# Attention output normalised in rows, one batch later, with the reciprocals spread through DRAM

## The chip, the cores and the metric

One core of a Trainium2 chip runs the kernel as one program. The metric is device time in microseconds, the median of several runs; lower is better.

## The reference

Inputs are `x` (32 batches of 128 x 512), a context of the same shape that serves as keys and values, a router of two experts and the weights of a feed-forward layer with 2048 hidden units. Cut to what matters:

```python
x = x + xattn(layernorm(x), ctx, ctx)     # 8 heads of 16 rows each, 512 queries and keys
#   qk  = einsum('bdm,bdn->bmn', qh, kh) / 4
#   ret = einsum('bmn,bcn->bcm', softmax(qk), vh)       # (32, 128, 512)
x = x + ffn(layernorm(x))                 # each of the 4096 rows goes to the likelier of 2 experts
#   h = x @ w_fc[e].T ; a = square(where(h >= 0, h, h / 2)) ; out = a @ w_proj[e].T * top_weight
```

A batch's attention output has its 128 rows (8 heads x 16 features) on partitions and the 512 queries in the free dimension. The denominator of the softmax belongs to a head and a query: within a row it differs from column to column, and 16 rows share it.

## The kernel before

The program has two parts. The first, which the change touches, walks over the 32 batches: attention, residual, statistics, the choice of the expert, and a scatter of the 128 finished rows into a sorted buffer `sorted_rows` in DRAM. Beside it the weights are transposed and split for the second part, the feed-forward layer over the sorted rows, which starts when the last batch has been scattered.

All engines have their instruction streams written out by hand. `iterations` runs `it` from -3 to NB, and in iteration `it` different batches are at different stages: inputs and their statistics for batch it + 3, stacking of keys and queries for it + 2, scores for it + 1 and it + 2, exponentials and products for `it`, and normalisation, residual, statistics and routing for it - 1. An iteration has eight steps `s` of four positions `j`.

At each position PE makes one score matmul (L913) into one of four `v_bank`s for DVE, which takes its row maximum (L1187), and one matmul of shifted scores (L928) into one of three `a_bank`s for ACT, which takes the exponential into `probs` (L741). Once per step PE makes a product of values and probabilities for four heads (L942) into `o_bank`; `PRODUCT_AT` (L273) says ahead of which position. The stationary operand `vt` holds 16 value rows and 16 rows of ones per head, so `o_bank` has, for each of four heads, 16 rows of unnormalised output and 16 equal rows with the denominators. The four heads of a half batch g are accumulated over four steps, then ACT copies the bank to `o_sb[:, g]` (`o_evac`, L819, in steps 3 and 7).

The extra work of a step goes through the same banks: `V_MORE` (L271) says at which position DVE gets an extra bank, `A_MORE` (L272) the same for ACT (weight transposes in steps 1 and 3, the context's transpose in step 5, the count of routed rows in step 6). For DVE these are:

- steps 6 and 0: PE transposes `o_sb[:, g]` (four 128x128 transposes, L900), so that the queries lie on partitions; DVE's `norm` takes the reciprocal of the denominators (L1176) and multiplies by it (L1178) into `o_norm`;
- step 2: PE transposes `o_norm` back (L981), and `residual` adds `x_res` into `row` (L1196);
- step 4: the maxima are transposed for the shift (L986).

After the residual follow on DVE the row statistics (L1202, L1206), the router's difference (L1211) and the choice (L1219); PE counts (L964), ACT copies the ranks (L769), POOL computes places (`place`, L650 to L665) and scatters the rows (L701). Ahead of that POOL has, in order: values of the half 1 (`values`, L630), the power and bias of the input statistics (L622 to L675), one weight split (L640, L642), the low part of the keys (L682), the power of the row statistics, the low part of the queries (L690, behind a wait for the router's difference), values of half 0, the second weight split. SP issues all plain DMAs: inputs (L432, L439), the residual's load (L491), the weight stores and loads (L525, L528), the stacking of keys and queries (L460, L465, L467) and of the shifts (L483). ACT issues none. In steps 2 and 3 ACT also rounds keys (L797), forms and rounds queries (L790, L802).

From step 4 of iteration NB - 2 on there are no more scores, and the exponentials use two further banks.

Of the kernel before, what the change touches and what calls it, by code (L numbers as in the profile page):

```python
# [22 lines left out]
def build_program(nc, x, ctx, w_router, w_fc, w_proj, out):  # L23
# [38 lines left out]

    up_t = nc.dram_tensor("up_t", (NE, HB, P, 2 * KC * P), F32, kind="Internal").ap()
# [14 lines left out]
    with ExitStack() as outer:  # L78
# [46 lines left out]
        o_norm = sb("o_norm", [P, NCH, D], F32)  # L125
        rsum = sb("rsum", [P, NCH, GH], F32)
# [90 lines left out]
        rsum_done = [sem("rsum_done0"), sem("rsum_done1")]  # L217
# [34 lines left out]
        def iterations(emit):  # L252

            for it in range(-3, NB + 1):
                emit(it, it % RING)
# [36 lines left out]
        def v_exists(it, s, j):  # L292
            return has(score_unit(it, s, j)[0]) if j < MORE else has(it + {0: -1, 2: -1, 4: 1, 6: 0}[s])

        def a_exists(it, s, j):
            return has(quad(it, s)[0]) if j < MORE else has(it + {1: 0, 3: 0, 5: 3, 6: -1}[s])

        def filled(order, exists, it, place):
# [4 lines left out]
            return sum(exists(t, *entry) for t in range(-3, NB + 1) for n, entry in enumerate(order)  # L303
# [14 lines left out]
        DRAIN_V = [(t, *entry) for t in range(NB - 2, NB + 1) for entry in V_ORDER  # L318
                   if drained(t, entry[0]) and v_exists(t, *entry)]
        DRAIN_A = [(t, *entry) for t in range(NB - 2, NB + 1) for entry in A_ORDER  # L320
# [4 lines left out]
        def v_slot(it, s, j):  # L325
# [5 lines left out]
            return v_bank[n % len(v_bank)], filled(V_ORDER, v_exists, it, n - len(v_bank) + 1)  # L331
# [88 lines left out]
        def _(sp):  # L420
# [26 lines left out]
            def step(it, r):  # L447
# [151 lines left out]
        def _(pool):  # L599
# [26 lines left out]
            def values(it, b, g, slot):  # L626
# [4 lines left out]
                    vt[:, g, :, :, 0:DH],  # L631
# [12 lines left out]

            def place(it, b, slot_r):


                pool.wait_ge(a_read, a_through(it, 6, MORE))
# [18 lines left out]
            def step(it, r):  # L667
                b, last = it + 3, (r + 2) % RING
# [15 lines left out]
                if has(it - 1):  # L684
                    power(row[:, last, M + 1:M + 2], row[:, last, M + 1:M + 2], ve2, mv2_done, ve2_done, rstd2_done, it - 1)
                if has(b):
                    pool.wait_ge(q_hi_done, b + 1)
                    if has(it - 1):
                        pool.wait_ge(ldiff_done, it)
                    pool.tensor_tensor(qparts[:, LO, :], qf[:, :], qparts[:, HI, :].bitcast(F32),  # L690
                                       ALU.subtract).then_inc(q_lo_done, 1)
                if has(it + 1):
# [3 lines left out]
                if has(it - 1):  # L696

                    place(it, it - 1, last)
                    pool.wait_ge(slot_done, it)
                    pool.wait_ge(row_done, 2 * it)  # L700
# [6 lines left out]
            for it in range(-2, NB + 1):  # L707
                step(it, it % RING)
# [18 lines left out]
        def _(sc):  # L727
# [16 lines left out]
            def step(it, r):  # L744
# [7 lines left out]
                for s in range(NQ):  # L752
                    if s == 2 and has(b):
                        key_parts(it, b)
                    if s == 3 and has(b):
                        query_parts(it, b)
                    exps(it, s, range(1))
                    if s == 1 and has(it):
                        take_weights(it, s)
                    if s == 2 and has(b):  # L760
                        queries(it, b)
# [3 lines left out]
                    if s == 6 and has(it - 1):  # L765

                        sc.wait_ge(a_filled, a_through(it, s, MORE))
                        wait(sc, count_done, it - 1)
                        nc.scalar.activation(ranks[:, :], a_slot(it, s, MORE)[0][:, 0:2],  # L769
# [664 lines left out]
```

## Time and profile before

| what | value |
| --- | --- |
| median of 3 runs | 1609.73 us (1609.28 to 1612.34) |
| the profiled execution | 1607.03 us |
| its span, first to last instruction | 1605.3 us |
| busy share of the span: PE, DVE, ACT, POOL | 96%, 63%, 58%, 27% |
| last scatter of a batch is issued at | 812.5 us |

The page divides the span into 40 slices and gives each engine's busy share in tenths. DVE stands at 9 in the slices 4 to 19 and at 1 to 3 from the 22nd on, ACT at 8 in most of the first stretch and at 2 to 3 in the second, PE at 9 nearly throughout. Ends of matmuls are modelled, so PE's share is not its peak. The granted TensorE clock is at full speed in all but one slice (0.7, between the two parts). In the views, "idle before" is the time for which an engine stood still ahead of an instruction, and the arrow names what ended it.

### The profile page before, as it was taken

The numbers are of one execution on the slowest core, as the hardware profiler recorded it, in microseconds if no ns is written. First come the engines' busy times: TensorE is split into PE (matmuls) and PEld (weight loads), VectorE is DVE, ScalarE is ACT, GpSimd is POOL, SyncE is SP. The second block draws the span as 40 slices with busy tenths as digits, with TensorE's granted clock in tenths as the row PEclk, the third lists the DMA queues.
The fourth block names the chain that finished last, engine by engine and source line by source line (L and its number), as shares of the span: only waits on it lengthen the run. The fifth ranks groups of instructions, "written<-read, shape, count | busy, mean of one in ns | idle before, by whom it ended". The sixth has DMA issues, their size and how long they took to land. (4 is left out here: it accounts for less than half of the span.)

```text
span 1605.3 us, 25174 instructions
## 1 busy us (share of the span) xinstructions
PE 1542.0 (96%) x8340; PEld 948.3 (59%) x8340; DVE 1009.3 (63%) x1887; ACT 930.8 (58%) x1752; POOL 437.1 (27%) x817
## 2 busy tenths in 40 slices
PE   5999999999999999999859999999999999999997
PEld 2444444444444444444338777888888888888885
DVE  7899999999999999999332133232333323233322
ACT  2789888888888888888823233333333333333332
POOL 4354555555455455454310010010101001010100
PEclk9999999999999999999979999999999999999999
DMA  4455554555665665674247766666666666666640
GB/s 152 148 170 177 188 189 159 199 186 190 226 209 177 215 214 180 207 232 129 87 158 291 290 225 210 205 210 210 210 210 201 218 186 208 211 210 184 215 136 27
DMA packets 156943, 306.93 MB, mean 191 GB/s; under 512 B 12240, under 2 KB 49104, under 8 KB 156048
## 3 DMA queue, kind: packets, MB, share of 16 engines
q1 hardware_dynamic: 151536, 288.21, 55.6%
q0 software_dynamic: 5280, 17.11, 2.7%
q8 instruction: 69, 1.13, 0.3%
q14 instruction: 58, 0.48, 0.1%
HBM read 202.18 MB, written 50.92 MB: 158 GB/s over the span
## 5 line engine op out<-in xcount | busy, mean ns | idle before, releaser
L1187 DVE TENSOR_REDUCE maxes<-v_bank 128x1 f32<-128x512 f32 x1024 | 633.8, 676 | 6.8 <-PE v_bank L913 5.4
L741 ACT ACTIVATE probs<-a_bank 128x512 f32<-128x512 f32 x1007 | 535.0, 605 | 92.7 <-PE a_bank L928 87.5
L913 PE MATMUL v_bank<-kst,qst 64*128 64x512 f32 x1024 | 403.2, 472 | 13.3 <-DMA qst<-pad_row 9.0
L928 PE MATMUL a_bank<-qst,kst 64*128 64x512 f32 x1007 | 370.8, 449 | 6.5 <-ACT probs L741 6.4
L928 PEld LDWEIGHTS a_bank<-qst,kst 64*128 64x128 f32 x1007 | 168.6, 185 | 288.2 <-ACT probs L741 187.9
L1337 DVE TENSOR_TENSOR leaky<-v_bank,half_h 128x512 f32<-128x512 f32 x132 | 91.3, 692 | 335.3 <-ACT half_h L847 335.3
L847 ACT ACTIVATE half_h<-v_bank 128x512 f32<-128x512 f32 x132 | 79.2, 600 | 379.8 <-PE v_bank L1074 333.8
L942 PE MATMUL o_bank<-probs,vt 128*32 128x512 f32 x2048 | 273.6, 606 | 5.7 <-ACT probs L741 5.0
L718 POOL DMA_INDIRECT out<-rows_in x33 | 34.7, 1051 | 748.1 <-DVE rows_in L1361 742.6
L1095 PE MATMUL a_bank<-w_buf,act_t 128*128 128x512 f32 x864 | 223.4, 397 | 0.0
L913 PEld LDWEIGHTS v_bank<-kst,qst 64*128 64x128 f32 x1024 | 176.3, 189 | 33.6 <-DVE maxes L1187 17.3
L1074 PE MATMUL v_bank<-f_even,w_buf 128*128 128x512 f32 x768 | 189.3, 396 | 0.0
L1095 PEld LDWEIGHTS a_bank<-w_buf,act_t 128*128 128x128 f32 x864 | 160.9, 188 | 38.1
L1348 DVE TENSOR_TENSOR act_t<-act,act_t 128x512 fp32r<-128x512 f32 x112 | 77.4, 691 | 144.3 <-ACT act_t L865 144.3
L1074 PEld LDWEIGHTS v_bank<-f_even,w_buf 128*128 128x128 f32 x768 | 144.3, 188 | 35.0
L1074 PE MATMUL v_bank<-f_single,w_buf 128*128 128x512 f32 x576 | 142.3, 396 | 0.0
L854 ACT ACTIVATE act<-leaky 128x512 f32<-128x512 f32 x132 | 83.4, 632 | 100.3 <-DVE leaky L1337 100.3
L1074 PEld LDWEIGHTS v_bank<-f_single,w_buf 128*128 128x128 f32 x576 | 108.2, 188 | 26.3
L642 POOL TENSOR_TENSOR w_parts<-w_raw,w_parts 128x512 fp32r<-128x512 f32 x64 | 82.1, 1283 | 5.3
L942 PEld LDWEIGHTS o_bank<-probs,vt 128*32 128x32 f32 x2048 | 41.3, 108 | 69.4 <-ACT probs L741 37.6
L865 ACT ACTIVATE act_t<-act 128x512 fp32r<-128x512 f32 x112 | 70.7, 632 | 3.5
L1095 PE MATMUL v_bank<-w_buf,act_t 128*128 128x512 f32 x240 | 69.3, 397 | 0.0
(133 smaller groups left out, 1478.2 us busy)
## 6 DMA issues: line engine op xcount, KB each, us to landing
w_buf<-up_t SPq DMA_DIRECT2D x120, 512.0 KB, 4.3
w_buf<-down_t SPq DMA_DIRECT2D x120, 512.0 KB, 4.2
kst<-kparts SPq DMA_DIRECT2D x96, 256.0 KB, 5.1
qst<-qparts SPq DMA_DIRECT2D x96, 256.0 KB
up_t<-w_parts SPq DMA_DIRECT2D x32, 512.0 KB, 3.9
down_t<-w_parts SPq DMA_DIRECT2D x32, 512.0 KB, 4.4
w_buf<-up_t SPq DMA_DIRECT2D x6, 2048.0 KB, 11.7
w_buf<-down_t SPq DMA_DIRECT2D x6, 2048.0 KB, 10.3
```

What stands on the lines that cost most here:

```text
L642: pool.tensor_tensor(w_parts[w][:, LO, :, :], w_raw[w][:, :, :], w_parts[w][:, HI, :, :].bitcast(F32), ALU.subtract).then_inc(w_split[w], 1)
L741: nc.scalar.activation(probs[:, q % 4, j, :], a_slot(it, s, j)[0][:, :], ACT.Exp, scale=SCALE).then_inc(a_read, 1)
L847: nc.scalar.activation(half_h[:, u % 2, :], t_slot(entry)[0][:, :], ACT.Copy, scale=0.5).then_inc(half_done, 1)
L854: nc.scalar.activation(act[:, u % 2, :], leaky[:, u % 2, :], ACT.Square).then_inc(act_done, 1)
L913: nc.tensor.matmul(bank[:, :], qst[top:top + HALF, slot, hp, c * P:(c + 1) * P], kst[top:top + HALF, slot, hp, :], start=True, stop=True). ...
L928: nc.tensor.matmul(bank[:, :], kst[top:top + HALF, slot, hp, c * P:(c + 1) * P], qst[top:top + HALF, slot, hp, :], start=True, stop=True). ...
L942: last = nc.tensor.matmul(o_bank[32 * hh:32 * hh + 32, :], vt[:, g, 2 * c + hh % 2, hh // 2, :], probs[:, q % 4, hh, :], start=(c == 0), s ...
L1074: last = nc.tensor.matmul(bank[:, :], weights[:, n % STREAM, w, k, :], features(q)[:, a, k, :], start=(k == 0 and (w, a) == (HI, HI)), sto ...
L1095: last = nc.tensor.matmul(y_bank[tile % len(y_bank)][:, :], act_t[:, u % ACTS, a, t * P:(t + 1) * P], weights[:, n % STREAM, w, :], start= ...
L1187: nc.vector.reduce_max(maxes[:, score_slot(r, s), n:n + 1], v_slot(it, s, j)[0][:, :], AX.X).then_inc(v_read, 1)
L1337: nc.vector.tensor_tensor(leaky[:, u % 2, :], t_slot(entry)[0][:, :], half_h[:, u % 2, :], ALU.max).then_inc(t_read, 1)
L1348: nc.vector.tensor_tensor(act_t[:, u % ACTS, LO, :], act[:, u % 2, :], act_t[:, u % ACTS, HI, :].bitcast(F32), ALU.subtract).then_inc(a_lo ...
```

## The change

Normalisation no longer turns the output around. The ones of `vt` are interleaved with the values, so that in `o_sb` the even rows are output and the odd rows denominators. ACT issues DMAs that copy the even rows of a half batch into `row` and one denominator row per head into `o_den` (128 x 32). DVE takes the reciprocals of both halves in one instruction; ACT stores them to `rec_rows` in DRAM (8 x 512) and loads them back, each head's row repeated for 16 partitions, into `o_scale` (128 x 512). POOL multiplies `row` by `o_scale` and adds `x_res`. The row statistics, the choice, the count, the placing and the scatter of a batch run in the iteration after that, so the loop has one iteration more. The orders of the extra banks, the products' positions and POOL's and ACT's streams are changed with it.

```diff
-            for it in range(-3, NB + 1):
+            for it in range(-3, NB + 2):
-        V_MORE = {0: 1, 2: 4, 4: 3, 6: 0}
-        A_MORE = {1: 1, 3: 4, 5: 1, 6: 2}
-        PRODUCT_AT = (3, 4, 3, 3, 2, 1, 2, 2)
+        V_MORE = {4: 3}
+        A_MORE = {1: 1, 3: 4, 5: 1, 7: 4}
+        PRODUCT_AT = (4, 4, 4, 3, 3, 4, 3, 2)
...
-            return v_bank[n % len(v_bank)], filled(V_ORDER, v_exists, it, n - len(v_bank) + 1)
+            return v_bank[(it * len(V_ORDER) + n) % len(v_bank)], filled(V_ORDER, v_exists, it, n - len(v_bank) + 1)
...
@@ SP
-                    if it > 0:
-                        sp.wait_ge(v_read, v_through(it, 2, MORE))
-                    sp.dma_start(x_res[:, :], x[it]).then_inc(res_loaded, 16)
                     store_weights(it, 1)
+                if has(it - 1):
+                    wait(sp, summed, it - 1)
+                    sp.dma_start(x_res[:, :], x[it - 1]).then_inc(res_loaded, 16)
...
@@ POOL
-                    vt[:, g, :, :, 0:DH],
+                    vt[:, g, :, :, 0:2 * DH:2],
...
+            def scale_rows(b, slot_r):
+                pool.wait_ge(scale_loaded, 16 * (b + 1))
+                pool.wait_ge(o_sent[0], 32 * (b + 1))
+                pool.wait_ge(o_sent[1], 32 * (b + 1))
+                pool.tensor_tensor(row[:, slot_r, 0:M], row[:, slot_r, 0:M], o_scale[:, :], ALU.mult).then_inc(scaled, 1)
+                pool.wait_ge(scaled, b + 1)
+                pool.wait_ge(res_loaded, 16 * (b + 1))
+                pool.tensor_tensor(row[:, slot_r, 0:M], row[:, slot_r, 0:M], x_res[:, :], ALU.add).then_inc(summed, 1)
...
-                if has(it - 1):
-                    power(row[:, last, M + 1:M + 2], ..., it - 1)
                 if has(b):
                     pool.wait_ge(q_hi_done, b + 1)
-                    if has(it - 1):
-                        pool.wait_ge(ldiff_done, it)
                     pool.tensor_tensor(qparts[:, LO, :], qf[:, :], qparts[:, HI, :].bitcast(F32),
                                        ALU.subtract).then_inc(q_lo_done, 1)
+                if has(it - 2):
+                    scale_rows(it - 2, last)
+                if has(it):
+                    split_weights(it, 1)
+                if has(it - 2):
+                    power(row[:, last, M + 1:M + 2], ..., it - 2)
+                    pool.wait_ge(ldiff_done, it - 1)
                 if has(it + 1):
                     values(it, it + 1, 0, (r + 1) % RING)
-                if has(it):
-                    split_weights(it, 1)
...
@@ ACT
                     if s == 2 and has(b):
-                        key_parts(it, b)
+                        queries(it, b)
...
                     exps(it, s, range(1))
+                    if s == 0 and has(it - 1):
+                        send(it - 1, 1)
...
                     if s == 2 and has(b):
-                        queries(it, b)
+                        key_parts(it, b)
+                    if s == 5 and has(it - 1):
+                        store_reciprocals(it - 1)
+                    if s == 6 and has(it - 1):
+                        spread_reciprocals(it - 1)
+                    if s == 7 and has(it):
+                        send(it, 0)
...
+            def send(b, g):
+                half = slice(g * HALF, (g + 1) * HALF)
+                sc.wait_ge(o_moved[g], b + 1)
+                wait(sc, rec_stored, 16 * b)
+                if b >= RING:
+                    sc.wait_ge(scattered, 16 * (b - RING + 1))
+                nc.scalar.dma_start(o_den[half, :], o_sb[1:P:32, g, :]).then_inc(o_sent[g], 16)
+                nc.scalar.dma_start(row[half, b % RING, 0:M], o_sb[0:P:2, g, :]).then_inc(o_sent[g], 16)
+            def store_reciprocals(b):
+                sc.wait_ge(rec_done, b + 1)
+                wait(sc, scale_loaded, 16 * b)
+                nc.scalar.dma_start(rec_rows.rearrange("h (k n) -> (h k) n", n=H * NCH),
+                                    o_den[:, :]).then_inc(rec_stored, 16)
+            def spread_reciprocals(b):
+                sc.wait_ge(rec_stored, 16 * (b + 1))
+                wait(sc, scaled, b)
+                nc.scalar.dma_start(o_scale[:, :], rec_rows.unsqueeze(1).to_broadcast([H, DH, M])).then_inc(scale_loaded, 16)
...
@@ PE: the transposes of o_sb (steps 0 and 6) and of o_norm (step 2) go; the count moves from step 6 to step 7
...
@@ DVE: norm and residual go; input_moments moves from (0, 1) to (0, 3), the row's
@@ statistics, moments, difference and choice from (3, 1) ... (4, 3) to (5, 1) ... (6, 4)
+            def reciprocals(b):
+                dve.wait_ge(o_sent[0], 32 * (b + 1))
+                dve.wait_ge(o_sent[1], 32 * (b + 1))
+                nc.vector.reciprocal(o_den[:, :], o_den[:, :]).then_inc(rec_done, 1)
...
             def row_stats(it, b, r):
-                dve.wait_ge(v_read, v_through(it, 2, MORE))
+                dve.wait_ge(summed, b + 1)
...
+                        if (s, j) == (4, 0) and has(it - 1):
+                            reciprocals(it - 1)
```

ACT's copy of the ranks moves from step 6 to the end of step 7 in the same way, and `o_evac` now waits for the sends of the batch before instead of for the transposes.

## Rows read from the trace of the kernel before

**Rows 1.** One line's instructions in the loop: count, ns minimum/median/maximum, first and last start.

```profile
L1142 DVE BATCH_NORM_STATS2 stats<-x_in x27: 682/683/686, 97.9 to 713.3; 128x6 f32<-128x512 f32 x27
```

**Rows 2.** Windows, the loop: length, busy of PE, PEld, DVE, ACT, POOL, clock, DMA.

```profile
97.90:713.30 615.40, 609.43 (x4032) 261.47 (x4031) 611.45 (x1197) 540.72 (x1067) 318.98 (x624) 1.00 0.59 194
```

**Rows 3.** Groups by line, DVE, loop: count, busy us, mean ns, idle before.

```profile
L1187 DVE TENSOR_REDUCE maxes<-v_bank 128x1 f32<-128x512 f32 x833 | 515.6, 676 | 1.3 <-PE v_bank L913 0.2
...
L1176 DVE RECIPROCAL rsum<-v_bank 128x16 f32<-128x16 f32 x52 | 12.6, 242 | 0.0
```

**Rows 4.** Groups by line, ACT, loop.

```profile
L741 ACT ACTIVATE probs<-a_bank 128x512 f32<-128x512 f32 x833 | 441.8, 605 | 68.4 <-PE a_bank L928 63.9
```

**Rows 5.** Timeline, DVE, one batch: start, us, instruction.

```profile
414.14 0.68 DVE L1196 TENSOR_TENSOR row<-v_bank,x_res 128x512 f32<-128x512 f32 x1
414.74 0.68 DVE L1187 TENSOR_REDUCE maxes<-v_bank 128x1 f32<-128x512 f32 x1
...
423.82 0.23 DVE L1176 RECIPROCAL rsum<-v_bank 128x16 f32<-128x16 f32 x1
...
424.43 5.00 DVE L1187 TENSOR_REDUCE maxes<-v_bank 128x1 f32<-128x512 f32 x8
```

**Rows 6.** Groups by line, the whole span: a smaller reciprocal.

```profile
L1330 DVE RECIPROCAL top_w<-den 128x4 f32<-128x4 f32 (+1 forms) x8 | 1.4, 180 | 0.3
```

**Rows 7.** Timeline, PE: one set of transposes and the matmul behind it.

```profile
404.81 0.66 PE L900 MATMUL v_bank<-ident,o_sb 128*128 128x128 f32 x4
...
405.40 0.49 PE L928 MATMUL a_bank<-qst,kst 64*128 64x512 f32 x1
```

**Rows 8.** DMA issues on SP by line: ns minimum/median/maximum, and landing where shown.

```profile
L483 SPq DMA_DIRECT2D qst<-cparts x64: 501/539/590, 40.6 to 775.0; - x64
...
L491 SPq DMA_DIRECT2D x_res<-in_x x32: 327/584/585, 67.0 to 791.3; - x32
...
DMA to landing us min/median/max: 2.7/3.0/4.3
...
L465 SPq DMA_DIRECT2D qst<-qparts x81: 551/964/1515, 119.9 to 737.8; - x81
...
L525 SPq DMA_DIRECT2D down_t<-w_parts x29: 598/599/621, 115.9 to 776.7; - x29
...
DMA to landing us min/median/max: 2.9/4.1/5.7
```

**Rows 9.** Windows of 1 us (columns as in Rows 2; the last two: DMA share, GB/s).

```profile
407.00:408.00 1.00, 1.00 (x8) 0.48 (x4) 0.97 (x4) 0.31 (x2) 0.23 (x1) 1.00 1.07 419
...
412.00:413.00 1.00, 1.00 (x10) 0.17 (x2) 1.00 (x3) 1.00 (x3) 0.71 (x1) 1.00 0.00 0
```

**Rows 10.** Timeline, DVE and ACT: the x statistics and the rounding of queries.

```profile
405.69 0.68 DVE L1142 BATCH_NORM_STATS2 stats<-x_in 128x6 f32<-128x512 f32 x1
...
414.08 0.65 ACT L802 ACTIVATE qparts<-qf 128x512 fp32r<-128x512 f32 x1
```

**Rows 11.** Timeline, POOL: placing, scatter, values, bias, weight split.

```profile
401.03 0.19 POOL L650 TENSOR_TENSOR ahead<-ranks,count 128x1 f32<-128x1 f32 x1 [1.19 <-ACT ranks L769]
...
404.38 0.65 POOL L630 COPY vt<-vt_next 128x256 f32<-128x256 f32 x1
...
408.75 0.27 POOL L675 TENSOR_SCALAR bias<-mv,rstd 128x1 f32<-128x1 f32 x1
...
410.13 1.29 POOL L642 TENSOR_TENSOR w_parts<-w_raw,w_parts 128x512 fp32r<-128x512 f32 x1
```

**Rows 12.** Timeline, end of the loop: last evacuation, row statistics, choice, last scatter.

```profile
803.56 0.60 ACT L819 ACTIVATE o_sb<-o_bank 128x512 f32<-128x512 f32 x1 [1.18 <-PE o_bank L942]
...
807.81 0.69 DVE L1202 BATCH_NORM_STATS2 stats<-row 128x6 f32<-128x512 f32 x1
...
809.55 0.16 DVE L1219 TENSOR_SCALAR to_one<-row 128x1 bf16<-128x1 f32 x1
...
812.48 1.12 POOL L701 DMA_INDIRECT sorted_rows<-row,slot  x1 [0.16 <-issue]
```

More of the change, by code:

```diff
@@ L302, in filled @@
                 return it * len(order) + (filled(order, exists, 2, place) - 2 * len(order))
-            return sum(exists(t, *entry) for t in range(-3, NB + 1) for n, entry in enumerate(order)
+            return sum(exists(t, *entry) for t in range(-3, NB + 2) for n, entry in enumerate(order)
                        if (t - it) * len(order) + n < place)
@@ L667, in step @@
             def step(it, r):
-                b, last = it + 3, (r + 2) % RING
+                b, last = it + 3, (r + 1) % RING
                 if has(it):
@@ L706, in _ @@
             constants()
-            for it in range(-2, NB + 1):
+            for it in range(-2, NB + 2):
                 step(it, it % RING)
@@ L764, in step @@
                     exps(it, s, range(1, 2))
[L765 to L769, printed above, removed]
-                                             ACT.Copy).then_inc(a_read, 1)
                     if s == 7 and has(it):
@@ L774, in step @@
                     if s == 3 and has(it):
+                        take_weights(it, s)
                         o_evac(it, 0)
-                        take_weights(it, s)
+                    if s == 7 and has(it - 2):
+                        sc.wait_ge(a_filled, a_through(it, s, MORE))
+                        wait(sc, count_done, it - 2)
+                        nc.scalar.activation(ranks[:, :], a_slot(it, s, MORE)[0][:, 0:2],
+                                             ACT.Copy).then_inc(a_read, 1)
+            def send(b, g):
[15 more added lines that the diff above has]
+                nc.scalar.dma_start(o_scale[:, :], rec_rows.unsqueeze(1).to_broadcast([H, DH, M])).then_inc(scale_loaded, 16)
             def next_values(it, r, b):
@@ L815, in o_evac @@
                 sc.wait_ge(pv_done, NQ * b + NCH * (g + 1))
-                if not isinstance(b, int) or b > 0:
-                    sc.wait_ge(v_filled, v_through(b, 0, MORE) if g else v_through(b - 1, 6, MORE))
+                wait(sc, o_sent[g], 32 * b)
                 nc.scalar.activation(o_sb[:, g, :], o_bank[:, :], ACT.Copy).then_inc(o_moved[g], 1)
@@ L960, in more_for_scalar @@
                     transposed(c_in, bank, a_filled)
[L961 to L962 removed]
+                if s == 7:
+                    pe.wait_ge(one_done, it - 1)
                     wait(pe, a_read, before)
@@ L1222, in step @@
             def step(it, r):
-                b, last, lr = it + 3, it - 1, (r + 2) % RING
+                b, last, lr = it + 3, it - 2, (r + 1) % RING
                 for s in range(NQ):
                     for j in range(NCH + 1):
-                        if (s, j) == (0, 0) and b:
+                        if (s, j) == (0, 1) and b:
                             input_stats(b)
-                        if (s, j) == (0, 1) and has(last):
-                            norm(it, s, last, 1)
-                        if (s, j) == (0, 1) and b:
+                        if (s, j) == (0, 3) and b:
                             input_moments(b)
```

75 lines of the change are left out of this document (20 added, 55 removed).

## The prediction, made before the changed kernel was run

> **What bounds the kernel now.** I read the busy shares by slice first: in the first half of the span, the attention loop, DVE is the fullest engine beside PE and ACT follows; in the second half PE is alone. The diff touches only the loop and its end, so the second half is taken as unchanged. Then the spacing of one instruction that runs once per batch, the statistics of x, gives the period: 97.9 to 713.3 us in 26 steps is 23.67 us [rows 1]. In exactly that stretch DVE is busy 611.45 of 615.40 us and ACT 540.72 [rows 2]; per period that is 23.52 and 20.80 us. The groups by line say what ended the idle time: the 833 reductions of DVE waited 1.3 us in all [rows 3], the 833 exponentials of ACT waited 68.4 us, nearly all for PE to fill a_bank [rows 4], or 2.6 us per period. So **DVE sets the period**, and ACT has 2.9 us of slack. PE's 609.43 busy us are no proof of a second bound, since ends of matmuls are modelled; it is woken by DVE and ACT giving back banks.
>
> The loop runs at this rate from about 74 us (batch iteration 1) to the middle of iteration 30: some 29.5 periods. The sum below is 29.5 times a change of period, plus a change of the drain.
>
> **The change, part by part.**
>
> *DVE.* Per batch it loses two normalisations and the residual. By start to start, reciprocal plus multiply take 423.82 to 424.43, 0.61 us, twice, and the residual 414.14 to 414.74, 0.60 us [rows 5]: 1.82 us. It gains one reciprocal of 128x32 in place of two of 128x16. The nearest rows are 0.242 us for 16 elements [rows 3] and 0.180 us for 4 or 5 [rows 6], so 5 ns an element and some 0.32 us for 32; ends of 0.17 (less its overlap with the next instruction) and 0.40; I take 0.25. DVE then needs 23.52 - 1.82 + 0.25 = **21.95 us**, and with today's 0.15 us idle 22.1.
>
> *PE.* It loses three sets of four transposes, 404.81 to 405.40 is 0.59 us a set [rows 7], so 1.77 us per batch. Nothing is added to it. This cannot lengthen the loop, and it fills a_bank earlier, which is what ACT waited for; the products are also issued one to three positions later in their steps, so that up to three banks are full when one begins.
>
> *ACT.* It loses nothing and gains six DMA issues per batch: two per half of the output (sums, rows), one store of reciprocals, one load that spreads them. No DMA is issued from ACT in this trace, so the price is bounded. Each issue holds its queue for as long as it takes on SP: 0.54 us for the small ones, 0.58 for a 256 KB load, 0.96 median for the stacking of queries [rows 8]. Nothing of it shows if the engine always has activations queued ahead (0), all of it shows if not: 6 x 0.58 = 3.5 us, and with 0.96 for the four that run beside SP's stacking 4 x 0.96 + 2 x 0.55 = 4.9. Below zero I exclude it: no instruction leaves ACT. ACT runs three a_banks, so about two exponentials of 0.53 us (441.8/833 [rows 4]) can stand behind the running point, some 1.06 us of cover. A single issue (0.55) fits under that; a pair (1.16 to 1.93) overruns by 0.1 to 0.9. I take 0.5 for each pair and 0.2 for each single, **1.4 us**, nearer to the covered end. ACT is then at 20.80 + 1.4 = 22.2 us.
>
> The Trainium skill (Perfetto Trace Analysis, Per-instruction lifecycle) says that an activation goes into a wait queue and leaves the sequencer free, while a DMA holds the sequencer from its wait to the last descriptor. By the first half my 1.4 would be nearer 0; no run so far shows either on ACT.
>
> *Waits behind these issues.* All six stand in ACT's own stream, so a wait there stops the exponentials behind it and, through a_bank, PE. The sends wait for an evacuation several activations older and for a scatter of three batches ago: nothing. The store waits for the DVE reciprocal one step earlier: nothing. The spread waits for the store's landing, one step of ACT later: four exponentials, the values' copy and the issue, 4 x 0.53 + 0.5 + 0.55 = 3.2 us. The smallest transfers whose landing is shown take 2.7 to 4.3 us (loads) and 2.9 to 5.7 (512 KB stores) [rows 8]; 16 KB should be at the lower end, and at this point of the period the DMA engines are near idle. I cost it at nothing; without that cover it is 0 to 2.5 us.
>
> The skill's DMA: Bandwidth & Descriptors (Anatomy of one DMA) puts a fixed cost near 2 us on each transfer, mostly the write receipt, heaviest in HBM. By it the store would be back before the spread; 2.7 us is the smallest landing of these rows.
>
> *Queues and DMA.* From 402 to 411 us the engines are saturated by the stacking (407 to 408: share 1.07, 419 GB/s), at 412 to 413 they are empty [rows 9]. Both sends fall into that stretch: 2 x 136 KB at some 400 GB/s push the end of the stacking back by 0.7 us. Who waits for it is the next rounding of queries on ACT at 414.08 [rows 10], with 2.5 us to spare: hidden, 1 us of cover left in a shorter period. The residual's load of x moves behind the weight store on SP and waits for the previous sum, which is many us old.
>
> *POOL* gains two 128x512 operations (1.28 us each, by the splits [rows 11]) on some 12.3 us busy of 23.67 [rows 2]. Its queue is passed twice. First, the sum must be there before DVE's row statistics, now at step 5. Queries are rounded 8.4 us after the x statistics (405.69 to 414.08 [rows 10]), plus 0.65, 1.28 and 2 x 1.3 us is 12.9; DVE reaches its slot after 0.6 + 21 x 0.60 + 0.8 = 14.0. Cover 1.1 us; without it DVE stalls directly. Second, the ranks are copied at the end of step 7 instead of step 6, so placing and scattering (401.03 to 404.38, 3.35 us) now end about 3.6 us into the next batch, and the value copy (0.65) and the power for the bias (1.3, ending 409.02) follow [rows 11]: bias ready 5.5 us in. ACT's queries, moved to the head of step 2, come after eight exponentials and a weight copy, 4.8 us, plus what the send pair costs. The same 0.5 us pays for both; not added twice.
>
> *Drain.* Today the last evacuation (803.56) to the last scatter (812.48) is 8.92 us [rows 12]. Then it will be: evacuation and send 1.8, landing 2.4, reciprocal 0.4, store 2.5, spread 2.8 (bounded by the landings of [rows 8]), two POOL steps 2.6, row statistics to choice 2.0 (807.81 to 809.71), count, ranks and placing 2.9: 17.4 us, and about 1.3 more as POOL must first scatter the batch before, 18.7. **+10 us**, 8 to 13.
>
> **Sum.** Two engines of almost equal load, 22.1 and 22.2 us, share three and four banks, so I allow 0.3 us of mutual waiting: period 22.5. 29.5 x (22.5 - 23.67) = -34.5; +10; -24.5 us. Profiled execution: 1607.03 us (span 1605.3, 1.7 around it), so 1582.5; the median of the runs is 2.7 above it, so **1585 us**.
>
> **The rivals.**
>
> A, *the issues hide* (chance 0.17): ACT stays near 21, DVE sets 22.1: 29.5 x -1.57 + 10 = -36, 1573 us. For it: ACT shows no idle put down to issue. Against: the pairs.
>
> B, *ACT's issues become the bound, slower* (0.25). Mechanism: the pairs at steps 7 and 0 stand in the stretch where SP issues seven stacking DMAs almost without a break and each takes up to 1.5 us [rows 8]; ACT's are slowed alike and nothing covers them. All six bare at 0.58 us: 20.80 + 3.5 + 0.3 = 24.6 us, +27 + 10, 1647 us; with two thirds of that (2.4 us, period 23.5) 1615; at 2.8 us (23.9) 1627. It decides from 2.2 us of exposed issue per batch, period 23.33. Against it: four of six issues could lie beside 1 us of queued work.
>
> The same page of the skill (Perfetto Trace Analysis, Per-instruction lifecycle) says that the descriptor generator is locked by one issue at a time and shared between the two issuing queues. By that rule ACT's sends also wait out one SP issue each, up to 0.96 us more, deep inside B. The trace before has one issuing queue and can't show it.
>
> C, *the spread waits for the store* (0.13): at a landing of 4.1 us the wait is 0.9 us on ACT, period 23.3, -11 + 10: 1609 us, no change. Or the sum is late for DVE by as much.
>
> **How the numbers follow.** Forecast 0.45, with its own range 1573 to 1600 (periods of 22.1 to 23.0). Measurement can tell some 0.2%, 3.2 us, from no change. Faster: forecast, A, and a part of C: 0.65. Same: most of what C leaves, 0.07. Slower: B and the rest, 0.28. The range goes down to 1567 (DVE at 21.9) and up to 1630 (B in part); I leave out the extreme of B.
>
> **What would show it.** Spacing of the x statistics 22.5 us; DVE still busy over 96% in the loop; ACT over 95% or waiting after its DMA rows. ACT's DMA rows of 0.55 us with the next activation starting on time favour A; rows near 1 us followed by gaps, with PE idle for a_bank, favour B; gaps before the spread favour C. From last evacuation to last scatter 18 to 19 us. I am wrong if PE, POOL or a stacking DMA turns out to end DVE's idle time.

## The result, and the profile after

The changed kernel takes **1650.39 us** (median of four, 1648.5 to 1651.87) against 1609.79 before: a ratio of 1.0248, 95% interval 1.0231 to 1.0266. Slower by 40.6 us, outside the forecast range, whose upper end was 1630. The profiled execution has a span of 1649.1 us.

The period, from the x statistics on DVE in the timeline as in [rows 1], start and duration in us:

```profile
97.40 0.68 DVE L1173 BATCH_NORM_STATS2 stats<-x_in 128x6 f32<-128x512 f32 x1
...
749.58 0.69 DVE L1173 BATCH_NORM_STATS2 stats<-x_in 128x6 f32<-128x512 f32 x1
```

That is 652.18 / 26 = **25.08 us**, where the forecast had 22.5 and the kernel before 23.67. The same stretch as one window, to be read beside [rows 2]:

```profile
97.40:749.60 652.20, 590.73 (x3722) 215.60 (x3720) 584.48 (x1094) 544.09 (x1066) 380.16 (x667) 0.99 0.69 205
```

DVE is busy 584.48 / 26 = 22.48 us per period, 90% of it, and ACT 20.93 (83%): neither sets the period any more. The waits in that stretch (engine, its line, what it waited for; us in total, times, longest) say what does:

```profile
DVE maxes L1209 <- PE v_bank L956: 64.2, 112, 2.4
ACT probs L754 <- PE a_bank L971: 47.0, 79, 1.8
ACT qparts L846 <- DMA qst<-pad_row: 25.0, 22, 2.2
ACT probs L754 <- issue: 15.0, 26, 0.8
ACT kparts L841 <- DMA kst<-kparts: 12.3, 13, 1.6
```

DVE's reductions, which had waited 1.3 us in all [rows 3], wait 64.2 us for PE. All but new on ACT (0.03 us per period before) are waits for DMAs: rounding the next queries into `qparts` and keys into `kparts` has to wait until SP's stacking transfers have read the last ones out, 37.3 us together, 1.43 per period. While ACT stands, PE gets no `a_bank` back, and the scores that it makes for DVE stand behind in the same queue.

Where the stacking goes shows in one iteration: SP's issues (start and duration in us), then windows of 2 us (columns as in [rows 2]; the last two are the busy share of the DMA engines and GB/s). ACT's spread is issued at 405.38, its four sends start between 407.53 and 411.67:

```profile
407.20 2.92 SPq L462 DMA_DIRECT2D kst<-kparts  x3
410.22 2.64 SPq L467 DMA_DIRECT2D qst<-qparts  x3
412.90 0.63 SPq L469 DMA_DIRECT2D qst<-pad_row  x1
417.31 0.60 SPq L434 DMA_DIRECT2D x_in<-in_x  x1
418.32 0.35 SPq L527 DMA_DIRECT2D up_t<-w_parts  x1
418.72 0.43 SPq L530 DMA_DIRECT2D wst<-in_L_ffn_w_fc  x1
```

```profile
404.00:406.00 2.00, 2.00 (x18) 0.64 (x14) 2.00 (x5) 1.38 (x3) 0.29 (x2) 1.00 0.58 171
406.00:408.00 2.00, 1.84 (x18) 0.64 (x14) 2.00 (x6) 1.88 (x4) 1.06 (x2) 1.00 1.10 256
408.00:410.00 2.00, 1.77 (x14) 0.44 (x9) 2.00 (x5) 1.46 (x4) 0.08 (x1) 1.00 0.89 177
...
420.00:422.00 2.00, 1.52 (x10) 0.68 (x14) 0.95 (x2) 1.40 (x3) 1.27 (x1) 1.00 1.00 383
422.00:424.00 2.00, 1.22 (x10) 0.22 (x7) 0.93 (x2) 1.44 (x3) 0.73 (x1) 1.00 0.22 85
```

The engines are busy without a break from about 404.7 to 422.4. Summed over the windows from 404 to 424 they move 5.3 MB, 300 GB/s. In the kernel before the burst ran from 399.5 to 411.2, 3.7 MB at 317 GB/s, then they were empty [rows 9], and the load of x with a weight store and load (1.05 MB, issued from 412.82) made a hump of their own from 414 to 418. So the burst is longer by 0.56 MB of ACT's queue (17.83 MB in 32 batches) and by those 1.05 MB, which it now runs into: SP's load of x waits until ACT has formed the queries (until 417.23 here), and the change put that ahead of the rounding of the keys, where it came behind it before. ACT's rounding stands still until the stacking is out, that of the keys until 419.31 and that of the queries until 422.56:

```profile
419.31 0.63 ACT L841 ACTIVATE kparts<-c_in 128x512 fp32r<-128x512 f32 x1 [1.59 <-DMA kst<-kparts]
...
422.56 0.63 ACT L846 ACTIVATE qparts<-qf 128x512 fp32r<-128x512 f32 x1 [1.17 <-DMA qst<-pad_row]
```

The new instructions (duration min/median/max in ns, first and last start in us), by line, each with its landing where the view gives one:

```profile
L806 ACTq DMA_DIRECT2D o_den<-o_sb x64: 542/562/1139, 69.6 to 835.6; - x64
L807 ACTq DMA_DIRECT2D row<-o_sb x64: 512/625/1251, 70.8 to 836.2; - x64
L820 ACTq DMA_DIRECT2D o_scale<-rec_rows x32: 624/625/638, 91.0 to 842.0; - x32
L1203 DVE RECIPROCAL o_den<-o_den x32: 341/343/354, 84.7 to 838.9; 128x32 f32<-128x32 f32 x32
...
L813 ACTq DMA_DIRECT2D rec_rows<-o_den x32: 320/321/348, 87.7 to 839.3; - x32
DMA to landing us min/median/max: 1.4/1.6/3.2
```

And the drain, as [rows 12], last evacuation to last scatter, 20.0 us:

```profile
834.95 0.60 ACT L862 ACTIVATE o_sb<-o_bank 128x512 f32<-128x512 f32 x1 [1.19 <-PE o_bank L985]
...
854.98 1.12 POOL L714 DMA_INDIRECT sorted_rows<-row,slot  x1 [0.16 <-issue]
```

The account: 26 periods x 1.41 = +36.7; drain 20.0 - 8.9 = +11.1; from the last x statistics to the last evacuation, 85.4 us instead of 90.3, -4.9 (the last iterations stack nothing any more). Together +43; the spans differ by 43.8.

### The profile page after: what moved, and what is told of

The parts are those of the page before. It is cut to its first block and busy times, and to the rows that moved or that the text cites. A ratio compares the mean times of both kernels' runs of the same rounds, so it can differ in the third digit from the quotient of the medians.

```text
span 1649.1 us, 24536 instructions
## 1 busy us (share of the span) xinstructions
PE 1515.4 (92%) x7956; PEld 894.9 (54%) x7956; DVE 974.8 (59%) x1759; ACT 933.2 (57%) x1752; POOL 516.2 (31%) x881
## 3 DMA queue, kind: packets, MB, share of 16 engines
q10 hardware_dynamic: 18432, 17.83, 3.9%
## 5 line engine op out<-in xcount | busy, mean ns | idle before, releaser
L1209 DVE TENSOR_REDUCE maxes<-v_bank 128x1 f32<-128x512 f32 x1024 | 642.9, 681 | 76.8 <-PE v_bank L956 72.9
L754 ACT ACTIVATE probs<-a_bank 128x512 f32<-128x512 f32 x1007 | 543.0, 610 | 86.6 <-PE a_bank L971 61.6
L971 PE MATMUL a_bank<-qst,kst 64*128 64x512 f32 x1007 | 404.7, 468 | 58.9 <-ACT probs L754 58.3
L956 PE MATMUL v_bank<-kst,qst 64*128 64x512 f32 x1024 | 420.4, 483 | 11.6 <-DMA qst<-pad_row 8.7
L985 PE MATMUL o_bank<-probs,vt 128*32 128x512 f32 x2048 | 277.1, 613 | 8.1 <-ACT probs L754 7.5
L985 PEld LDWEIGHTS o_bank<-probs,vt 128*32 128x32 f32 x2048 | 40.6, 108 | 75.4 <-issue 38.4
## 6 DMA issues: line engine op xcount, KB each, us to landing
w_buf<-up_t SPq DMA_DIRECT2D x6, 2048.0 KB, 12.3
```

The lines of the kernel that those rows point to most:

```text
L754: nc.scalar.activation(probs[:, q % 4, j, :], a_slot(it, s, j)[0][:, :], ACT.Exp, scale=SCALE).then_inc(a_read, 1)
L956: nc.tensor.matmul(bank[:, :], qst[top:top + HALF, slot, hp, c * P:(c + 1) * P], kst[top:top + HALF, slot, hp, :], start=True, stop=True). ...
L971: nc.tensor.matmul(bank[:, :], kst[top:top + HALF, slot, hp, c * P:(c + 1) * P], qst[top:top + HALF, slot, hp, :], start=True, stop=True). ...
L985: last = nc.tensor.matmul(o_bank[32 * hh:32 * hh + 32, :], vt[:, g, 2 * c + hh % 2, hh // 2, :], probs[:, q % 4, hh, :], start=(c == 0), s ...
L1209: nc.vector.reduce_max(maxes[:, score_slot(r, s), n:n + 1], v_slot(it, s, j)[0][:, :], AX.X).then_inc(v_read, 1)
```

## The experiments

All ratios are to the kernel before, run on the same chip. The last five columns are from each profile, us per period: the period itself, DVE busy, ACT waiting for the stacking, ACT idle put down to issue, DVE waiting for PE.

| run | median us | ratio, 95% interval | period | DVE | stack. | issue | DVE<-PE |
| --- | --- | --- | --- | --- | --- | --- | --- |
| before | 1609.79 | | 23.67 | 23.52 | 0.03 | 0 | 0.01 |
| changed | 1650.39 | 1.0231 to 1.0266 | 25.08 | 22.48 | 1.43 | 0.58 | 2.47 |
| E1 two buffers | 1610.20 | 0.9990 to 1.0009 | 23.48 | 22.43 | 0 | 0.67 | 0.84 |
| E2 small transfers | 1607.22 | 0.9976 to 0.9997 | 23.53 | 22.50 | 0.02 | 0.60 | 0.77 |
| E3 before + six DMAs | 1645.31 | 1.0185 to 1.0251 | 24.90 | 23.72 | 1.10 | 0.35 | 1.03 |
| E4 before + six small | 1611.97 | 0.9999 to 1.0020 | 23.77 | 23.55 | 0.17 | 0.09 | 0.06 |
| E5 small spread | 1623.21 | 1.0049 to 1.0091 | 24.11 | 22.47 | 0.50 | 0.53 | 1.42 |
| E6 small sends | 1616.48 | 1.0025 to 1.0058 | 23.78 | 22.49 | 0.25 | 0.62 | 1.10 |
| E7 sends in step 4 | 1748.96 | 1.0836 to 1.0885 | 28.32 | 22.83 | 0 | 0.02 | 5.43 |
| E8 E7, two buffers | 1742.49 | 1.0804 to 1.0843 | 27.98 | 22.82 | 0 | 0.03 | 5.11 |
| E9 rows in steps 4, 5 | 1644.89 | 1.0182 to 1.0235 | 24.28 | 22.52 | 0.43 | 0.25 | 1.52 |
| E10 E9, two buffers | 1632.00 | 1.0109 to 1.0159 | 23.94 | 22.52 | 0 | 0.17 | 1.11 |
| E11 no transfers | 1596.18 | 0.9900 to 0.9935 | 23.06 | 22.36 | 0 | 0.06 | 0.45 |
| E12 E1, old positions | 1636.23 | 1.0148 to 1.0189 | 24.25 | 22.42 | 0 | 0.34 | 1.71 |
| E13 sends on SP | 1617.97 | 1.0026 to 1.0075 | 23.84 | 22.18 | 0.80 | 0 | 1.09 |
| E14 E13, two buffers | 1610.26 | 0.9984 to 1.0011 | 23.63 | 22.12 | 0 | 0.02 | 0.25 |
| E15 SP, sums sooner | 1620.32 | 1.0038 to 1.0079 | 23.92 | 22.37 | 0.92 | 0.02 | 1.37 |
| E16 E15, two buffers | 1595.23 | 0.9891 to 0.9923 | 23.06 | 22.37 | 0 | 0.02 | 0.44 |
| E17 E16, keys sooner | 1592.72 | 0.9869 to 0.9905 | 22.97 | 22.36 | 0 | 0 | 0.45 |

**E1 to E4: is it the stacking, the issues, or the new order?** E1 gives `kparts` and `qparts` a second buffer (its room is that of two weight pieces, which are loaded after the loop instead). For the queries, cut; the same is done for the keys:

```diff
-                wait(sc, q_stacked, 16 * (SPLIT + 1) * b)
+                wait(sc, q_stacked, 16 * (SPLIT + 1) * (b - 1))
-                nc.scalar.activation(qparts[:, HI, :], ...
+                nc.scalar.activation(qbufs[b % 2][:, HI, :], ...
```

> The changed kernel with two buffers each for the rounded keys and queries (kparts, qparts), so that ACT need not wait until the stacking of the batch before has landed. The second buffers lie in a part of w_buf that is loaded 2 x 512 KB later for it. Theory S (the transfers that ACT now issues delay the landing of the stacking, and ACT waits for that ahead of its roundings, 37 us in 26 periods): both waits go, period from 25.1 to 23.0 to 23.7 us, time 1590 to 1612. Theory I (the six issues in ACT's stream cost the exponentials their place): period within 0.3 us of 25.1, time over 1640. Theory R (the new order of statistics, ranks and POOL's work costs it): as I.

E2 keeps all six transfers, with 32 of 512 columns in the sends of rows and the spread:

```diff
-nc.scalar.dma_start(row[half, b % RING, 0:M], o_sb[0:P:2, g, :]) ...
+nc.scalar.dma_start(row[half, b % RING, 0:32], o_sb[0:P:2, g, 0:32]) ...
...
-nc.scalar.dma_start(o_scale[:, :], rec_rows.unsqueeze(1).to_broadcast([H, DH, M])) ...
+nc.scalar.dma_start(o_scale[:, 0:32], rec_rows[:, 0:32].unsqueeze(1).to_broadcast([H, DH, 32])) ...
```

> The changed kernel with all six issues of ACT in their places, but the row sends and the spread carry 32 of 512 columns (the rest of the rows is not computed). Theory S: the stacking lands as early as before the change, roundings do not wait, period 22.5 to 23.5 us, time 1580 to 1605. Theory I: as many issues, so period within 0.3 us of 25.1, over 1640. Theory R: over 1640.

E3 keeps the work and the order of the kernel before and adds six transfers of the change's sizes, at its places in ACT's stream, into tiles that nothing reads (in the room of the same two weight pieces, again loaded after the loop); E4 makes them small as in E2:

```diff
+                    if s == 0 and has(it - 1):
+                        send(it - 1, 1)
...
+                    if s == 5 and has(it - 1):
+                        store_reciprocals(it - 1)
+                    if s == 6 and has(it - 1):
+                        spread_reciprocals(it - 1)
+                    if s == 7 and has(it):
+                        send(it, 0)
```

> The kernel before, plus six DMAs on ACT of the sizes and at the places of the changed kernel, into buffers that nothing reads. Theory S: the stacking lands late here too, roundings wait 1 to 2 us per batch, period 24.5 to 25.5, time 1630 to 1665. Theory I: as S in time, but the roundings do not wait and the gaps stand behind ACT's issues. Theory R: period under 24, time under 1620.

> The kernel before plus the same six DMAs on ACT, row copies and spread cut to 32 of 512 columns. Theory S: period 23.7 to 24.0, time 1610 to 1620. Theory I: as with the full sizes, 1630 to 1665. Theory R: 1610.

The four agree with theory S, though E2 ends 2 us above its range. A second buffer, which in the loop takes away that wait (and two weight pieces, which E3 moves too without gain), takes 40 us off; cutting the bytes with every issue in place takes off 43; and the six transfers, put into the kernel before, cost it 35 us (two runs). The waits of E3 (columns as above) show it in a kernel whose DVE work and order are the old ones:

```profile
ACT kparts L835 <- DMA kst<-kparts: 28.3, 14, 2.8
DVE maxes L1227 <- PE v_bank L953: 26.7, 46, 1.8
ACT probs L749 <- issue: 9.1, 26, 1.1
```

Six issues with few bytes (E4) add 0.10 us per period to the kernel before, no more than its measurement can tell from nothing.

**E5 and E6: which transfer?** Each makes one of the two edits of E2.

> The changed kernel with the spread cut to 32 of its 512 columns (16 KB instead of 256 KB); the rest of the scale is constant, so this part of the computation is left out. Sends as in the changed kernel. Theory S1, the sends of rows beside the stacking are what delays it: waits of ACT for the stacking stay near 1.0 us per period, 1630 to 1645 us. Theory S2, the spread ahead of the stacking is: waits below 0.3, 1605 to 1615 us.

> The changed kernel with both sends of rows cut to 32 of 512 columns (8 KB instead of 128 KB each); the rest of the rows is constant, so this part is left out. Sums, store and spread as in the changed kernel, all issues in place. Theory S1: waits of ACT for the stacking below 0.4 us per period, 1608 to 1620 us. Theory S2: waits stay above 1 us, 1635 to 1650 us. If neither run alone comes down to 1615 us, both transfers have a part.

Without the sends' bytes the waits are as S1 has them (0.25 us), without the spread's they lie between the theories (0.50). Neither run comes down to 1615 us, E6 by 1.5 us only; without both (E2) it is 1607: both transfers have a part, and the parts don't add. Without the spread's bytes the period is 0.97 us shorter, without those of the sends 1.30, without both 1.55.

**E7 to E10: the transfers in the quiet stretch.** E7 moves both pairs of sends to step 4 (that of the second half later, from step 0; that of the first half sooner, from step 7), and with them reciprocals, store and spread (to steps 6, 6 and 7), with a second buffer for the sums. Cut:

```diff
-                    if s == 0 and has(it - 1):
+                    if s == 4 and has(it - 1):
                         send(it - 1, 1)
...
-                    if s == 5 and has(it - 1):
+                    if s == 6 and has(it - 1):
                         store_reciprocals(it - 1)
-                    if s == 6 and has(it - 1):
+                    if s == 7 and has(it - 1):
                         spread_reciprocals(it - 1)
...
+                    if s == 4 and has(it):
+                        send(it, 0)
```

> The changed kernel with both pairs of sends moved from steps 7 and 0 to step 4, where the DMA engines of the changed kernel are nearly idle; reciprocals, store and spread follow two steps, one step and one step later than before, with a second buffer for the sums. Nothing else moves and the stacking buffers stay single. Theory S (sends delay the stacking because they lie in front of and beside it): the waits of ACT for the stacking shrink from 1.4 us per period to below 0.3, period some 23.5 us, 1605 to 1615 us. Rival Q (any traffic of ACT's queue costs, since the stacking has no slack left wherever the bytes go; the spread of 256 KB is now in step 7, closer to the stacking): period 24.5 to 25.1, 1635 to 1650 us.

> The kernel of the previous run with two buffers for the split keys and queries as well. Theory S: the stacking is out of the way in both, so the time equals the changed kernel with two buffers, 1610 us, within 5 us. Rival I (gaps around ACT's pairs of sends at steps 7 and 0 are what keeps the period at 23.5 us): with the pairs elsewhere the gaps move but do not vanish, so no difference either if I holds at any place, and 1590 to 1600 us if it is the place that matters.

The theories of both runs missed by 99 us and more, by a wait that none of them had. In E7's waits:

```profile
DVE maxes L1209 <- PE v_bank L956: 141.2, 180, 4.0
ACT probs L754 <- PE a_bank L971: 92.1, 115, 2.0
ACT probs L754 <- DMA rec_rows<-o_den: 84.0, 26, 4.1
```

and the store's line with its landing:

```profile
L813 ACTq DMA_DIRECT2D rec_rows<-o_den x32: 320/353/609, 94.2 to 946.3; - x32
...
DMA to landing us min/median/max: 2.2/5.4/6.4
```

The same 16 KB that land in 1.6 us in the quiet stretch land in 5.4 at the head of the burst, and the spread stands in ACT's stream behind that: 84.0 / 26 = 3.2 us per period with ACT stopped. This is rival C of the prediction, at another place than the change's. PE, which did nothing from 402 to 404, was then granted 0.50 of its clock from 406 to 408, the lower of its two levels (1.2 of 2.4 GHz), and 0.92 over the loop; how much of E7's time the clock took, no run here separates. The Trainium skill (DMA: Bandwidth & Descriptors, Latency and other measured facts) says that the access latency of HBM grows from 0.2 us on average to 2 us at high load; the direction agrees with these two landings, but the 3.8 us between them are more than that, and what part is queueing behind other packets no run here separates.

E9 moves the sends of the rows alone (to steps 4 and 5) and leaves the sums, store and spread. Cut:

```diff
+                    if s == 4 and has(it - 1):
+                        send_rows(it - 1, 1)
+                    if s == 5 and has(it):
+                        send_rows(it, 0)
```

> The changed kernel with only the two sends of rows (128 KB each) moved to steps 4 and 5, where the DMA engines are nearly idle; the sends of the sums, the store and the spread stay where the change put them, buffers stay single. Theory S, the sends of rows beside the stacking delay it: ACT's waits for the stacking fall from 1.43 us per period below 0.4 and the period to some 23.5 us, 1605 to 1615 us. Rival W, it is the spread of 256 KB just ahead of the stacking that delays it: the waits stay above 1 us and the time above 1638 us. In between, each has a part.

> The kernel of the previous run with two buffers for the split keys and queries. Theory S: nothing is left for the second buffer to hide, 1605 to 1612 us, the same as the run before within 5 us. Rival W: it takes back all that was left, to 1608 us.

Its sends of rows land in 2.6 us (median), and ACT's wait for the stacking falls from 1.43 to 0.43 us per period, near the 0.4 that S had. The time does not follow: the period is 24.28 and, with two buffers, 23.94 us against 23.48 of E1, and 1645 and 1632 us lie far outside S's ranges; only E9's time is one that rival W had, though its waits are not. A new wait stands at the values' copy of step 5, where a send of rows is now issued beside it, 0.65 us per period in E10; E1 does not have it:

```profile
ACT vt_next L842 <- PE a_bank L987: 16.9, 26, 1.5
```

Why PE is late for just this copy was not tried.

**E11 and E12: what is left when the stacking is out of the way?** E11 leaves out sends, store and spread and the waits for them; all computing instructions stay. E12 is E1 with the old positions of the products:

```diff
-        PRODUCT_AT = (4, 4, 4, 3, 3, 4, 3, 2)
+        PRODUCT_AT = (3, 4, 3, 3, 2, 1, 2, 2)
```

> The changed kernel without the six transfers of ACT: sends, store and spread are left out, so the rows and their scale are stale and the output is not the reference's; every operation of DVE, POOL, PE and every activation stays. Rival I (the issues in ACT's stream cost the 1 us by which the two-buffer kernel misses the predicted period): period 22.4 to 22.7 us, drain shorter by 7 us, some 1575 to 1585 us. Theory M (ACT and DVE wait for each other through PE's banks, because both are near full in the new order of work): period stays at 23.2 to 23.5, some 1597 to 1605 us.

> The changed kernel with two buffers for the split keys and queries, and the positions of the products in PE's steps put back to those of the kernel before. Rival P (the later products leave PE late for one of the two engines): DVE's waits for v_bank go from 0.84 us per period to below 0.3, period 22.6 to 23.0, 1580 to 1598 us. Theory M: the positions are not the cause, period within 0.2 us of 23.48, 1605 to 1615 us; slower by up to 10 us if the later positions were needed.

E11 gives **23.06 us**: with no DMA of ACT at all the new order of work does not run at 22.5, and it lies nearer to theory M than to I, just under M's range. From there to E1 are 0.42 us, the issues in ACT's stream and what their bytes still cost there. E12 shows that the later positions are needed, 0.77 us per period worse without them, more than either theory allowed.

**E13 to E17: the sends on another queue.** E13 lets SP issue the four sends, a pair behind the first weight store and a pair behind the residual's load; store and spread stay on ACT. E15 issues the sums of the second half right behind the stacking, ahead of the load of x:

```diff
+                if has(it - 1):
+                    send_sums(it - 1, 1)
                 if it == -2:
                     load_inputs(1)
```

> The changed kernel with the four sends (sums and rows) issued by SP, one pair after the first weight store and one pair after the residual's load, instead of by ACT; store and spread stay on ACT, buffers single. Rival I (the difference of 0.42 us per period between the two-buffer kernel and the kernel without transfers is ACT's issues): period 23.1 to 23.3 us, ACT's idle time put down to issue below 0.2 us per period, 1598 to 1605 us, if the stacking, which SP issues 1.2 us later, is not late. Theory S with no part for the issues: the stacking is undelayed as in the run before, 1605 to 1615 us; with the stacking late by SP's longer list, 1620 to 1640 us.

> The kernel of the previous run with two buffers for the split keys and queries, so that a late stacking is hidden. Rival I: 23.1 to 23.3 us per period, 1597 to 1604 us, below the kernel before. If the issues are not what the 0.42 us per period are, 1608 to 1612 us as with two buffers alone.

> The changed kernel with the four sends issued by SP as in the earlier run of that kind, but the sums of the second half sent right behind the stacking's issues instead of after the first weight store, some 4 us sooner. DVE's wait for the sums (0.50 us per period in that run) goes. Theory M2 (what keeps DVE from its own 22.2 to 22.4 us per period is waits ahead of single instructions, each with a cause, not the sharing of banks as such): period down by 0.3 to 0.5 from 23.84, the stacking still costs, 1603 to 1612 us. If mutual waiting takes it back: 1614 to 1620 us.

> The kernel of the previous run with two buffers for the split keys and queries. In the earlier run of that kind DVE was busy 22.12 us of 23.63 per period and waited 1.13 for the sums, 0.25 for PE. Theory M2: without the wait for the sums the period is 22.5 to 22.8, some 26 periods shorter by 0.8 to 1.1, 1580 to 1590 us, faster than the kernel before by 1.2 to 1.8%. If mutual waiting of ACT and DVE through PE's banks holds it (23.06 in the kernel without transfers), 23.0 to 23.2, 1594 to 1600 us.

ACT's idle time put down to issue goes to nothing, as theory I said, but the times are not its own: 1618 us in E13 and 1610 in E14, where it had 1598 to 1605 and 1597 to 1604. In E13 the stacking is late again (0.80 us per period). In E14 DVE waits instead for the sums, 1.13 us per period:

```profile
DVE o_den L1210 <- DMA o_den<-o_sb: 29.4, 26, 2.0
```

With that wait removed, E16 runs at 23.06, the period of E11, and at 1595.23 us beats the kernel before by 0.8 to 1.1%. E16 makes all six transfers with all their bytes, so the 0.42 us between E11 and E1 hang on when and from which queue the sends are issued, and not on the bytes as such. Theory M2, which had 22.5 to 22.8, is refuted by E16, and it missed E15 too: on single buffers the stacking sets the period, so DVE's wait only moved to PE. E17 moves the rounding of the keys to step 0:

```diff
-                    if s == 2 and has(b):
+                    if s == 0 and has(b):
                         key_parts(it, b)
```

> The kernel of the previous run (four sends on SP, two buffers) with one activation moved: the rounding of the keys goes from step 2, where it stands between the queries and their rounding, to step 0. Nothing else changes. Theory M2, the wait of 0.44 us per period that DVE has left for PE comes from these three activations in a row (ACT late, PE late for DVE): the wait goes below 0.15 and the period from 23.07 to 22.7 to 22.8, 1584 to 1590 us. If ACT and DVE wait for each other wherever the activations stand, the wait moves to another place and the time stays at 1592 to 1598 us.

M2 missed again: DVE's wait stays, 0.45 us per period, once in each. PE's timeline of E17 shows it, and DVE's behind it:

```profile
400.81 0.50 PE L986 MATMUL a_bank<-qst,kst 64*128 64x512 f32 x1 [0.53 <-ACT probs L782]
...
401.25 1.07 PE L1000 MATMUL o_bank<-probs,vt 128*32 128x512 f32 x8
...
402.25 0.72 PE L971 MATMUL v_bank<-kst,qst 64*128 64x512 f32 x2
...
402.81 2.57 DVE L1224 TENSOR_REDUCE maxes<-v_bank 128x1 f32<-128x512 f32 x4 [0.44 <-PE v_bank L971]
```

PE waits 0.53 us for ACT to give back an `a_bank`, then come a score, the eight matmuls of a product (1.07), and only then the scores for DVE, which by then has used up its banks. So these rows point to PE's one order for two consumers; whether another order would close the gap was not tried.

## Why the prediction was wrong

**Queues and DMA** is the step that failed. It read rightly that the stretch is saturated, that both sends fall into it and that a rounding on ACT waits for its end, and it sized the delay at 0.7 us, "hidden, 1 us of cover left". Four things were wrong or missing.

First, which rounding waits. The step took that of the queries, with 2.5 us to spare. In the kernel before ACT rounds the keys ahead of that and waits there for the keys' transfers. In the same batch the last of these, issued at 403.60, took 6.4 us to land (410.0), and the rounding started 0.7 us later; in two batches it already waited:

```profile
410.69 0.65 ACT L797 ACTIVATE kparts<-c_in 128x512 fp32r<-128x512 f32 x1
...
ACT kparts L797 <- DMA kst<-kparts: 0.6, 2, 0.5
```

So little cover was left. In E3, which keeps that order, 28.3 of the 28.5 us of waiting are the keys'; in the changed kernel, which rounds the keys later, 12.3 of 37.3.

Second, the spread of 256 KB was not counted, though it is issued 1.8 us ahead of the stacking: with it 0.56 MB at some 300 GB/s are 1.9 us. Without its bytes (E5) the period is 0.97 us shorter.

Third, a stacking so delayed meets the next load of x and weight transfers, another 1.05 MB or 3.5 us, that had followed after a pause. This fits the parts of E5 and E6 not adding, as would any cover that hides the first part of a delay; no run holds those transfers back.

Fourth, the cover was read as a distance, while the wait closes a loop: SP's first stacking issue at 407.20, the queries' rounding released at 422.56, SP's next first stacking issue (behind the transfers of steps 4 and 5, gated on step 6) at 433.61. One turn is 15.4 + 11.0 = 26.4 us here, 25.08 on average. While that loop is longer than DVE's need, DVE's saving is worth nothing.

E1 prices the step: 25.08 - 23.48 = 1.60 us per period, 40 us. The rest of the 2.58 us between the forecast 22.5 and 25.08 is 0.42 from E1 to E11 and 0.56 that E11 keeps. The other steps:

- **Mutual waiting**, allowed 0.3 us, and **DVE's 21.95 us** are the second miss. With all else out of the way (E11, E16) the period is 23.06: in E11 DVE is busy 22.36, waits 0.45 for PE, and has small gaps of 0.25. Of the 0.41 above 21.95, the reciprocal took 0.34 instead of 0.25, and the reductions are busy for 520.5 us in E11's 26 periods against 515.6 [rows 3], 0.19 a period; the other 0.13 is not traced to a row.
- **ACT's issues**: 1.4 us forecast; 0.58 shown as idle on ACT, at most 0.42 of the period (E1 against E11). The sign and the pairs as the costly ones were right: without the pairs (E13) the 0.58 is gone. The size lay between the forecast and rival A's nothing, and it did not decide; rival B came out on its side, slower, but by another mechanism. The rule of the Trainium skill that stood beside B (Perfetto Trace Analysis, Per-instruction lifecycle: an issue locks a shared generator) would lengthen ACT's issues beside SP's. The issues of the rows have a median of 0.63 us there against 0.52 in step 4 (E7), those of the sums 0.56 at both places; only the longest, 1.25 and 1.14, could have waited out a whole issue of SP, and in E7 the longest of the sums is 1.18 as well.
- **PE**: no work added, as forecast, and E12 shows that the moved products earn something. But the 0.45 us that E11, E16 and E17 keep are a wait of DVE for PE.
- **POOL**: no cost, as forecast: no wait of DVE for it shows, and ACT's queries waited 0.7 us for its bias in the 26 periods together.
- **The spread's wait for the store**: nothing, as forecast; 1.6 us of landing under 3.2 of cover. E7 shows the price of the other place.
- **The stacking as the cause** was named, beside PE and POOL, in the last sentence of the prediction as what would make it wrong, and left out of the rivals with their prices.
- **Drain**: 18.7 forecast, 20.0 measured; its order, POOL scattering the batch before first (846.45) and then scaling (847.60), was as forecast.

## What to carry to other kernels

When DMAs are added, draw the buffer loop that runs through the queue they join: what releases the transfer, when it lands, who may then overwrite its source, and how soon that releases the next. Look for the first instruction that waits for it, not the last. Where that loop has hardly any cover, as here (0.7 us of 23.67 in the batch shown), bytes added to its queue can lengthen the period, and a second source buffer (here worth 40 us) comes before a saving on an engine. Price an added transfer by where the burst then ends and what it meets there, and a short store that something waits for by where in the burst it is issued.

## What was not expected of the hardware

- A 16 KB store into DRAM landed in 1.6 us (median) in the quiet stretch and in 5.4 at the head of the burst.
- From 407 to 408 us the DMA busy share was 1.09 in the changed kernel and 1.07 in the one before [rows 9], and the rate 196 GB/s and 419: the share alone says little of the rate.
- An issue on ACT took 0.32 to 0.63 us in its queue (medians, changed kernel), yet six of them with few bytes added 0.10 us per period to a kernel in which ACT had slack (E4).
